# The first feed-forward product of a transformer stack as three float32r matmuls of high and low parts

### Which function is being tuned?

```python
def attn_layer(x, Wqkv, qs, ksc, Wo):      # 16 heads of 64, windows of 32
    q, k, v = split(x @ Wqkv)
    q, k = rotary(l2norm(q) * qs), rotary(l2norm(k) * ksc)
    return local_attention(q, k, v) @ Wo   # each window sees itself and the one before
def ffn_layer(x, g, bln, W1, b1, W2, b2):  # W1 is 128 x 682, W2 is 341 x 128
    xn = (x - mean) / sqrt(var + 1e-05) * g + bln
    a, gate = split(xn @ W1 + b1)
    return a * gelu(gate) @ W2 + b2
def stack(x):
    for i in range(6):
        x = attn_layer(shift_tokens(x), Wqkv[i], ...) + x
        x = ffn_layer(shift_tokens(x), ln_g[i], ..., b2[i]) + x
    return x
x = x + 0.5 * stack(layernorm(x))
x = x + global_attention(layernorm(x))
x = x + 0.5 * stack(layernorm(x))
```

### Which lines change?

W1 is loaded into one raw buffer instead of two. In every second step ScalarE copies the raw W1 (128 x 682) to a float32r high part, and GpSimd subtracts it from the raw W1 to make the low part. The layer norm's last operation (ScalarE) writes a float32r high part, and a new VectorE operation, `low_affine`, makes its low part; in VectorE's order it stands behind `subtract_max` of unit `u + 2` and ahead of `hide`. The first product takes three float32r matmuls in place of one float32 matmul; the third one of each chunk reads the low part and waits for it. The gated product is written over the gate, and the tile `hidden` is gone.

```diff
-        w1 = sb("w1", [P, 2, 2 * FF])
+        w1 = sb("w1", [P, 2 * FF])
+        w1_split = sb("w1_split", [P, 2, 2, 2 * FF], F32R)
...
-        ln_aff = sb("ln_aff", [P, CT])
+        ln_aff = sb("ln_aff", [P, 2, CT], F32R)
...
# SyncE, load_layer
-                    sp.dma_start(w1[:, side, :], w_1[layer]).then_inc(wff_in[side], 16)
+                    need(sp, up_low, k)
+                    sp.dma_start(w1[:], w_1[layer]).then_inc(wff_in[side], 16)
...
# TensorE, up
-                pe.wait_ge(wff_in[side], 32 * (m // 4 + 1))
+                pe.wait_ge(up_low, m // 2 + 1)
                 for c, bank in enumerate(banks):
                     f, rows = CHUNKS[c]
-                    mm(bank[0:rows, 0:t], w1[:, side, first + f:first + f + rows], ln_aff[:, 0:t],
-                       start=True, stop=True).then_inc(done, 1)
+                    high, low = (w1_split[:, side, i, first + f:first + f + rows] for i in range(2))
+                    mm(bank[0:rows, 0:t], high, ln_aff[:, 0, 0:t], start=True, stop=False)
+                    mm(bank[0:rows, 0:t], low, ln_aff[:, 0, 0:t], start=False, stop=False)
+                    pe.wait_ge(ln_low, m + 1)
+                    mm(bank[0:rows, 0:t], high, ln_aff[:, 1, 0:t], start=False, stop=True).then_inc(done, 1)
...
# ScalarE
-                run(ln_aff[:, 0:TOK[m]], ln_out[:, 0:TOK[m]], ACT.Identity, bias=vecs[:, LAYER[m], 5:6]).then_inc(ln_done, 1)
+                need(act, ln_low, m)
+                run(ln_aff[:, 0, 0:TOK[m]], ln_out[:, 0:TOK[m]], ACT.Identity, bias=vecs[:, LAYER[m], 5:6]).then_inc(ln_done, 1)
+
+            def split_up_high(m):
+
+                k = m // 2
+                if m % 2:
+                    return
+                act.wait_ge(wff_in[k % 2], 32 * (k // 2 + 1))
+                need(act, values_up, NC * (m - 2))
+                run(w1_split[:, k % 2, 0, :], w1[:], ACT.Copy).then_inc(up_high, 1)
...
                 unit(split_weights, u + 3)
+                step(split_up_high, n)
                 step(guess_deviations, n - 1)
...
# VectorE
+            def low_affine(m):
+
+                dve.wait_ge(ln_done, m + 1)
+                v.scalar_tensor_tensor(out=ln_aff[:, 1, 0:TOK[m]], in0=ln_out[:, 0:TOK[m]], scalar=vecs[:, LAYER[m], 5:6],
+                                       in1=ln_aff[:, 0, 0:TOK[m]].bitcast(F32), op0=ALU.add, op1=ALU.subtract)\
+                    .then_inc(ln_low, 1)
...
-                    v.scalar_tensor_tensor(out=hidden[0:rows, c, 0:t], in0=bank[0:rows, 0:t],
+                    v.scalar_tensor_tensor(out=gate[0:rows, c, 0:t], in0=bank[0:rows, 0:t],
...
                 unit(maxima, u + 2)
                 unit(subtract_max, u + 2)
+                step(low_affine, n - 1)
                 step(hide, n - 1)
...
# GpSimd
+            def split_up_low(m):
+
+                k = m // 2
+                if m % 2:
+                    return
+                pool.wait_ge(up_high, k + 1)
+                high, low = (w1_split[:, k % 2, i, :] for i in range(2))
+                tt(low, w1[:], high.bitcast(F32), ALU.subtract).then_inc(up_low, 1)
...
                 unit(split_weights, u + 2)
+                step(split_up_low, n)
                 unit(scale_scores, u + 2)
```

More of the change, by code:

```diff
@@ L220, in macaron @@
         ln_out = sb("ln_out", [P, CT])
-        ln_aff = sb("ln_aff", [P, CT])
+        ln_aff = sb("ln_aff", [P, 2, CT], F32R)
         gate = sb("gate", [P, NC, CT])
-        hidden = sb("hidden", [P, NC, CT])
         v_flat = V[:].rearrange("p r j f -> p (r j f)").rearrange("p (i s) -> p i s", s=S)
@@ L273, in macaron @@
         ln_scaled, ln_done, edge_set = sem("ln_scaled"), sem("ln_done"), sem("edge_set")
+        ln_low, up_high, up_low = sem("ln_low"), sem("up_high"), sem("up_low")
         centred_kept = sem("centred_kept")
@@ L662, in down @@
                 pe.wait_ge(gelu_done, NC * m + 2)
+                pe.wait_ge(wff_in[side], 32 * (m // 4 + 1))
                 for c in range(NC):
@@ L665, in down @@
                     rows = CHUNKS[c][1]
-                    last = mm(DOWN_BANK[:, 0:t], w2[0:rows, side, c, :], hidden[0:rows, c, 0:t],
+                    last = mm(DOWN_BANK[:, 0:t], w2[0:rows, side, c, :], gate[0:rows, c, 0:t],
                               start=(c == 0), stop=(c == NC - 1))
@@ L915, in gates @@
                 nc.scalar.preload_act_table_set(GELU_TABLES)
-                need(act, hidden_set, NC * m)
+                need(act, ff_down, m)
                 for c, bank in enumerate(GATE_BANK):
```

### Where does the old version spend its time?

How to read it: one execution, slowest core, us unless ns; L and a number is a source line. 1 busy time by engine, 2 the same in 40 slices (tenths; PEclk the granted TensorE clock), 3 DMA queues, 4 the chain that set the end, 5 groups by cost and what they waited for, 6 DMA issues and landing times.

```text
span 1064.1 us, 30572 instructions; the slowest of 8 cores (1058.6 to 1064.1 us)
## 1 busy us (share of the span) xinstructions
PE 945.9 (89%) x11104; PEld 715.2 (67%) x11104; DVE 822.7 (77%) x2053; ACT 843.9 (79%) x1936; POOL 487.2 (46%) x463
## 2 busy tenths in 40 slices
PE   2889999999999999999877679999999999999995
PEld 1667767777777777777654457777777777777674
DVE  2798888888888889888724497787877987878782
ACT  2488898989888989989832368888879889888874
POOL 5454636545545555454500154444534544544330
PEclk9899999999999999999988789999989999999896
DMA  8310130040031022022200040050130120300100
GB/s 244 94 29 3 47 76 2 2 118 5 3 103 20 2 62 61 2 61 62 81 1 1 0 116 7 2 121 2 42 82 2 61 62 2 110 13 2 17 7 8
DMA packets 65475, 46.10 MB, mean 43 GB/s; under 512 B 52016, under 2 KB 53808, under 8 KB 65072
## 3 DMA queue, kind: packets, MB, share of 16 engines
q1 hardware_dynamic: 65328, 44.15, 15.9%
HBM read 37.67 MB, written 0.18 MB: 36 GB/s over the span
## 4 chain that ended last, share of the span: by engine, by line
PE 63%; ACT 12%; issue 11%; DVE 10%; DMA 1%; POOL 1%; SPq 1%; DVEq 0%; ACTq 0%; POOLq 0%
PE psum L559 13%; PE psum L597 6%; PE psum L423 6%; PE psum L433 5%; PE psum L584 5%; PE psum L483 4%; PE psum L639 4%; PE psum L486 4%; PE psum L484 3%; ACT squares L854 3%; PE psum L666 2%; ACT band L835 2%; PE psum L517 2%; DVE q_terms L1115 1%; DMA wv<-w_v_dram 1%
## 5 line engine op out<-in xcount | busy, mean ns | idle before, releaser
L1351 POOL TENSOR_TENSOR probs<-probs,inv_sum 128x512 f32<-128x512 f32 (+1 forms) x96 | 89.8, 935 | 331.8 <-DVE inv_sum L1076 331.8
L559 PE MATMUL psum<-khat,q_rotated 128*32 128x256 f32 x2608 | 170.2, 391 | 11.8 <-issue 11.8
L483 PE MATMUL psum<-xs,wqk_split 128*128 128x256 f32 (+2 forms) x384 | 123.5, 322 | 28.7 <-ACT xs L784 21.7
L1359 POOL TENSOR_TENSOR k_rotated<-k_terms 128x512 f32<-128x512 f32 (+2 forms) x96 | 106.9, 1114 | 78.1 <-DVE k_terms L1115 78.1
L1366 POOL TENSOR_TENSOR q_rotated<-q_terms 128x512 f32<-128x512 f32 (+2 forms) x96 | 106.9, 1113 | 68.3 <-DVE q_terms L1115 67.9
L559 PEld LDWEIGHTS psum<-khat,q_rotated 128*32 128x32 f32 x2608 | 82.9, 111 | 71.9 <-issue 31.6
L1115 DVE SCALAR_TENSOR_TENSOR k_terms<-psum,vecs,rotary 128x512 f32<-128x512 f32 (+2 forms) x192 | 118.0, 656 | 4.1 <-ACT squares L854 4.0
L1344 POOL TENSOR_TENSOR probs<-probs,inv_q 128x512 f32<-128x512 f32 (+1 forms) x96 | 89.8, 935 | 67.5 <-DVE probs L1106 66.9
L1115 DVE SCALAR_TENSOR_TENSOR q_terms<-psum,vecs,rotary 128x512 f32<-128x512 f32 (+2 forms) x192 | 117.9, 655 | 0.0
L486 PE MATMUL psum<-xs,wqk_split 128*128 128x256 f32 (+2 forms) x384 | 113.0, 294 | 5.0 <-DVE xs L1037 4.9
L820 ACT ACTIVATE band<-probs_t 32x256 f32<-32x256 f32 (+1 forms) x288 | 109.5, 380 | 9.3 <-DVE probs_t L1085 5.1
(11 more groups left out here) (136 smaller groups left out, 2049.1 us busy)
## 6 DMA issues: line engine op xcount, KB each, us to landing
wqk<-w_qk_dram SPq DMA_DIRECT2D x48, 256.0 KB, 5.3
wv<-w_v_dram SPq DMA_DIRECT2D x12, 512.0 KB, 6.3
wo<-w_o_dram SPq DMA_DIRECT2D x12, 512.0 KB, 4.5
khat<-khat SPq DMA_DIRECT2D x48, 128.0 KB, 3.5
rotary<-rot_dram SPq DMA_DIRECT2D x2, 2048.0 KB, 10.8
w<-w_dram SPq DMA_DIRECT2D x12, 341.0 KB, 5.2
w<-w_dram SPq DMA_DIRECT2D x12, 192.0 KB, 5.7
V<-mask_dram SPq DMA_DIRECT2D x1, 768.0 KB, 5.5
```

The costliest lines, as they stand in the source:

```text
L483: mm(out, high, xs[:, 0, 0:TOK[n]], start=True, stop=False)
L559: last = mm(bank[WIN * q:WIN * (q + 1), j * width:(j + 1) * width], qr[:, ab, WIN * i:WIN * (i + 1)], khat[:, gw, ab, :, WIN * i:WIN * (i ...
```

### How fast was the old version?

| what | value |
|---|---|
| time, median of two runs | 1066.59 us |
| profiled execution, its own time | 1065.9 us |
| span of its slowest core | 1064.1 us |
| spans of the eight cores | 1058.6 to 1064.1 us |
| granted TensorE clock, by core | 0.951 to 0.958 |
| busy, PE (TensorE matmul) | 945.9 us, 89% |
| busy, PEld (TensorE weight load) | 715.2 us, 67% |
| busy, ACT (ScalarE) | 843.9 us, 79% |
| busy, DVE (VectorE) | 822.7 us, 77% |
| busy, POOL (GpSimd) | 487.2 us, 46% |
| chain that ended last | PE 63%, ACT 12%, issue 11%, DVE 10% |

### Did it help?

Run time went up by 6.5%.

The changed kernel takes 1135.19 us (median of 11 runs), the kernel before 1065.95 us (median of 10). The ratio is 1.0646, with a 95% interval of 1.0626 to 1.0665: 69 us slower, where 25 us had been forecast and 1103 us was the upper end. In some executions of most kernels here the cores of one die show a lower clock and take some per cent longer; the medians are of all executions, the ratios leave those out.

What follows compares the result with a forecast made beforehand. The prediction took TensorE to bound the kernel where the change acts. It summed 16 us for 13 wide steps, 7 us for 11 narrower ones and 2 us for ScalarE's copy to 25 us: 1091 us, range 1077 to 1103.

Steps and rivals of the forecast that it cites:

- TensorE bounds the kernel there: At the first feed-forward product: TensorE busy for 89% of the span, with 63% of the chain of waits.
- the third pass waits for the low half: First feed-forward product: TensorE stands still after two passes until VectorE, behind maxima and subtraction, makes the low half at 225.84 us.
- The low half takes 0.42 us: VectorE's new operation, sized as a third of the 1.26 us of the gated product's three operations.
- the stop is 1.75 us: TensorE, first feed-forward product: idle from 224.08 us, after two passes, until the low half at 225.84 us.
- a step of 256 columns loses 1.2 us: 1.75 us lost, 0.7 us gained, plus the last pass's drain; 13 such steps make 16 us.
- The eleven narrower steps lose 0.6 us each: Steps under 256 columns, with a shorter subtraction: estimated 0.6 us each, 7 us for the 11.
- The passes save 0.7 us a step: First feed-forward product: eighteen float32r passes take 2.16 us against 2.86 us for twelve, if nothing stops them.
- ScalarE's copy costs 2 us in all: Copy of 682 columns in every second step, about 0.77 us each, estimated to cost 2 us in all.
- GpSimd's subtraction delays only what is needed later: GpSimd's subtraction only delays a product that ScalarE needs later; no separate cost given.
- The feed-forward part hangs together in a line, with no slack: Gated product, second product, new state and next projection depend in a line, so no slack takes up the loss.
- the rival: TensorE's later waits, for squares and new input, absorb most; a third of 25 us stays: 1074 us; no chance of its own.

### Why the prediction missed

The main cause of the 69 us (ratio 1.0646) is one wait: TensorE's third pass needs the low half of the layer norm's output, and VectorE makes it behind the maxima and the subtraction of the scores that TensorE has just run. With that one operation moved ahead of them in VectorE's order, and all else kept, the kernel takes 0.9997 times the time before. With the old float32 product, all the added work and the wait, it takes 1.0419 times; with the same and no wait, 1.0007 times. The other part of the 69 us is TensorE's clock: with the stop filled by passes that nothing reads the ratio is 1.0391, so about 27 us (1.0646 less 1.0391, of 1066 us) go with the idle time and not with the lateness.

Point by point:

- *TensorE bounds the kernel there, the third pass waits for the low half, and this stands behind the two score operations.* Right: two passes, then a stop of 2.08 us that VectorE's new operation ends.
- *The low half takes 0.42 us, a third of the three operations of the gated product, so that the stop is 1.75 us and a step of 256 columns loses 1.2 us.* This is the step that failed first. In the first stack the operation takes 0.95 to 1.02 us beside GpSimd. The row it was sized by reads one operand from PSUM and one from SBUF; the new operation reads both from SBUF, while GpSimd is at its sums in SBUF. With GpSimd's key sums held back until it is done, it takes 0.48 us, the idle time that the trace shows is 1.52 us instead of 2.08 us, and the ratio is 1.0377. Counted as the forecast counted it, from 0.24 us behind the first pass's start to the third pass's start, the stop is then 1.79 us, and ten steps of 256 columns take 436.4 us, 1.5 us each more than before: the rest of this step of the forecast was nearly right. The Trainium skill's page "SBUF — State Buffer", in "Who interferes with whom", states that a VectorE instruction with two SBUF inputs contends with a GpSimd instruction that reads SBUF; these runs agree (1.02 us beside the key sums, 0.48 us without). In the changed kernel ten steps of 256 columns went from 421.4 to 444.1 us: 2.3 us each.
- *The eleven narrower steps lose 0.6 us each, by estimate.* This is the step that failed by most: ten of them went from 367.2 to 402.3 us, 3.5 us each. With eight passes that nothing reads in the stop they take 377.6 us, so that 2.5 us of each step came back with the granted clock, 0.96 there and 0.87 in the changed kernel (0.94 before), and 1.0 us stayed. The wait itself is worth 1.0 to 2.0 us a step: with the float32 product, adding it took these ten steps from 357.3 to 377.2 us, at 0.98 and 0.95. The forecast put the clock at nothing, without a reason: the sum held every term at the clock of before.
- *The passes save 0.7 us a step.* Over-sized. Without the stop the eighteen passes take 2.39 us from the start of the first to the end of the last, against 2.86 us for the twelve: 0.47 us. The second product starts 0.39 us earlier against the first pass (2.81 us, before 3.20 us). With the low half made early, so that no stop is left, ten steps of 256 columns take 418.1 us, 0.3 us each less than before; over the whole kernel nothing of it can be told (0.9997).
- *ScalarE's copy costs 2 us in all, and GpSimd's subtraction delays only what is needed later.* Borne out: with the old product and all the added work together the ratio is 1.0007, with an interval of 0.9991 to 1.0022, which has the 2 us inside it.
- *The feed-forward part hangs together in a line, with no slack.* Right, and the rival, that later waits of TensorE take most of the loss up, fell: in the wide steps the second product starts 1.95 us later against the first pass (5.15 us, before 3.20 us), and a step is some 2 us longer.

What stays open is why the clock falls behind eight of the ten stops of the narrow steps, and beside only three of eleven, for 3.4 us each, in the wide steps, which stop longer.

### What carries over to other kernels?

When an operation is added to an engine that works in order, read what stands in front of it in that engine's list and what those operations wait for: here the new operand hung on results that its reader had just produced, and one moved line was worth 6%. Size a new operation by a row with the same operands in the same memories, and look at what runs beside it. A stop in front of a busy TensorE costs its own length and, where the clock falls behind it, more; the granted clock of the stretch says which.

### What did the runs show of the hardware?

- The VectorE operation that makes the low half of 128x256, with both operands in SBUF, took 0.95 to 1.02 us beside GpSimd's sums of 128x512, ending 0.27 to 0.29 us behind them, and 0.47 to 0.49 us without. The trace shows the longer time as busy and not as a wait. In the kernel where VectorE came first (low half at 183.77 us, GpSimd's query sums at 183.93 us), GpSimd's operation took 1.46 us; in the changed kernel, with no low half beside it, 1.27 us.
- Stops of TensorE of 1.1 to 1.4 us, one a step, were followed within a microsecond by 1.2 GHz in eight of ten narrow steps, for some 17 us in four and some 3.4 us in four. The low mean came only with both the stop and the float32r passes: with the float32 passes and a wait at nearly the same place (stops of 0.96 and 1.36 us in the narrow steps, against 1.13 and 1.41 us) the granted clock was 0.949 to 0.960, with the float32r passes and no stop 0.952 to 0.959, with both 0.918 to 0.925. Eight useless passes in the stop brought it to 0.953 to 0.958. The Trainium skill's page "TensorE: Matmul & The Clock Gate", in "Part 1: The HAM clock gate", states that "activity releases the throttle"; the filled stop agrees.
